# Query projected with its features on partitions, its scaled sum formed by ScalarE in four blocks

## What was changed

The projection swaps its operands: the weight block is loaded and the turned x moves through, so q comes out with features on partitions, in four blocks of 128 columns. ScalarE, in four instructions with a bias for each partition, takes it from PSUM; the high and low parts are written straight to `qT`, and the transposing transfer of q goes. The scores keep high and low parts apart: four column blocks of three passes, for two halves of the partitions, 128 columns each, against keys that are masked by head (the other head's 32 rows are zero). These keys are made for one batch at a time, by two instructions each of ScalarE and VectorE and one copy by ScalarE, in place of 8 stacking transfers in the setup and two copies a batch.

```diff
-            "Wq": ins["L0_xattn_Wq"][query_order].T, "bq": ins["L0_xattn_bq"][query_order],
+            "Wq": ins["L0_xattn_Wq"][query_order].T, "bq": ins["L0_xattn_bq"][query_order].reshape(-1, P).T,
# SyncE
-            def stack_keys():
-                ...
-            def turn_q(b, t):
-                due(sp, (q_lo, at(b, t) + 1),
-                    (s_made, at(b, t) - 1), alone=True)
-                sp.dma_start_transpose(qT[:, t % 2], q_parts[:, t % 2]...)
# GpSimd
             def q_rest(b, t):
                 due(pool, (q_hi, at(b, t) + 1), alone=True)
-                parts_of = q_parts[:, t % 2].rearrange("p g u a d -> p a (g u) d")
-                rest(parts_of[:, LOW], q_sum[:, t % 2].rearrange("p (h d) -> p h d", d=HD),
-                     parts_of[:, HIGH]).then_inc(q_lo, 1)
+                rest(qT[:, t % 2, LOW].rearrange("p c n -> p (c n)"), q_sum[:, t % 2],
+                     qT[:, t % 2, HIGH].rearrange("p c n -> p (c n)")).then_inc(q_lo, 1)
# ScalarE
+            def keys_high(b, t):
+                ...
+                due(act, (s_made, at(b, t) - 4))
+                for u in range(HPC // 2):
+                    act.activation(batch_keys[:, 0, HIGH, :, u], key_batches[:, :, b + t // TPB], ACT.Identity,
+                                   bias=0.0, scale=key_gains[:, u:u + 1]).then_inc(keys_hi, 1)
+            def copy_keys(b, t):
+                due(act, (s_made, at(b, t) - 4))
+                due(act, (keys_lo, 2 * b + 2))
+                act.activation(batch_keys[:, 1], batch_keys[:, 0], ACT.Copy).then_inc(keys_copied, 1)
+            def take_q(b, t):
+                ...
+                due(act, (q_made, at(b, t) + 1))
+                due(act, (q_lo, at(b, t) - 1))
+                for c in range(C):
+                    last = act.activation(q_sum[:, t % 2, P * c:P * c + P], ps_q[:, P * c:P * c + P], ACT.Identity,
+                                          bias=bq_cols[:, c:c + 1], scale=factors[:, QUERY:QUERY + 1])
+                last.then_inc(q_kept, 1)
             def q_high(b, t):
                 due(act, (q_kept, at(b, t) + 1))
-                due(act, (q_turned[t % 2], rounds(b, t) * 16))
-                high(q_parts[:, t % 2, :, :, HIGH]..., q_sum[:, t % 2]...).then_inc(q_hi, 1)
+                due(act, (s_made, at(b, t) - 1))
+                high(qT[:, t % 2, HIGH].rearrange("p c n -> p (c n)"), q_sum[:, t % 2]).then_inc(q_hi, 1)
             step = staged((-5, first_norm), (-1, place_keys), (1, exponentials), (1, p_high), (-5, n1_high), (6, second_norm),
-                          (6, n2_high), (3, o_high), (-2, q_high))
+                          (6, n2_high), (-2, take_q), (3, o_high), (-2, q_high))
# VectorE
-            def take_q(b, t):
-                ...
-                dve.scalar_tensor_tensor(out=q_sum[:, t % 2], in0=ps_q[:], scalar=factors[:, QUERY:QUERY + 1], in1=bq_rows[:],
-                                         op0=ALU.mult, op1=ALU.add).then_inc(q_kept, 1)
-            step = staged((-7, stat1), (8, result), (1, maximum), (1, shift), (3, reciprocals), (-2, take_q),
-                          (3, take_o), (4, o_rest), (5, residual), (-7, moments1), (1, p_rest), (5, stat2),
+            step = staged((-7, stat1), (8, result), (1, maximum), (1, shift), (3, reciprocals),
+                          (3, take_o), (4, o_rest), (5, residual), (-1, next_keys), (-7, moments1), (1, p_rest), (5, stat2),
                           (5, moments2))
# TensorE
             def scores(b, t):
-                due(pe, (q_turned[t % 2], rounds(b, t) * 16 + 16))
+                due(pe, (q_lo, at(b, t) + 1))
                 ...
-                for g in range(PAIRS):
-                    for kind in range(2):
+                for c in range(C):
+                    for i, (left, right) in enumerate(PASSES):
                         for half in range(2):
-                            last = pe.matmul(ps_s[:, half, KEYS * g:KEYS * g + KEYS], qT[of_head, t % 2, g],
-                                             batch_keys[of_head, t // 4 % 2, kind, g], ...)
+                            last = pe.matmul(ps_s[:, half, P * c:P * c + P].rearrange("p (u n) -> p u n", n=KEYS),
+                                             qT[of_pair, t % 2, left, c], batch_keys[of_pair, t // 4 % 2, right, c], ...)
             def queries(b, t):
                 ...
-                for c in range(C):
-                    for i, (left, right) in enumerate(PASSES):
-                        last = pe.matmul(ps_q[:], n1T[:, t % 2, left, c], WqT[:, right, c], ...)
+                for j in range(C):
+                    for c in range(C):
+                        for i, (left, right) in enumerate(PASSES):
+                            last = pe.matmul(ps_q[:, P * j:P * j + P], WqT[:, left, c, P * j:P * j + P], n1T[:, t % 2, right, c], ...)
```

More of the change, by code:

```diff
@@ L98, in sem @@
             return stack.enter_context(nc.semaphore(name))
-        key_stack = sb("key_stack", [P, 2, PAIRS, B * KEYS], F16)
-        batch_keys = sb("batch_keys", [P, 2, 2, PAIRS, KEYS], F16)
+        key_cols = sb("key_cols", [P, C, B * KEYS], F32)
+        batch_keys = sb("batch_keys", [P, 2, 2, C, HPC // 2, KEYS], F16)
         value_blocks = sb("value_blocks", [P, 2, B, PAIRS, VW], F16)
@@ L110, in xattn_ffn_kernel @@
         ident = sb("ident", [P, P], F32)
+        bq_cols = sb("bq_cols", [P, C], F32)
         bk_cols = sb("bk_cols", [P, C], F32)
+        head_mask = sb("head_mask", [P, HPC // 2], F32)
+        key_gains = sb("key_gains", [P, HPC // 2], F32)
         peaks = sb("peaks", [P, 3, 8], F32)
@@ L132, in xattn_ffn_kernel @@
         q_sum = sb("q_sum", [P, 2, D], F32)
-        q_parts = sb("q_parts", [P, 2, PAIRS, 2, 2, HD], F16)
-        qT = sb("qT", [P, 2, PAIRS, P], F16)
+        qT = sb("qT", [P, 2, 2, C, P], F16)
         kv_parts = ffn
@@ L199, in xattn_ffn_kernel @@
         query_ready = sem("query_ready")
-        kv_hi, kv_lo, keys_spread, values_spread = map(sem, ("kv_hi", "kv_lo", "keys_spread", "values_spread"))
-        filled, ones_set, ffn_hi, ffn_lo = map(sem, ("filled", "ones_set", "ffn_hi", "ffn_lo"))
+        v_hi, v_lo, keys_hi, keys_lo, keys_copied, values_spread = map(
+            sem, ("v_hi", "v_lo", "keys_hi", "keys_lo", "keys_copied", "values_spread"))
+        filled, ones_set, mask_set, ffn_hi, ffn_lo = map(sem, ("filled", "ones_set", "mask_set", "ffn_hi", "ffn_lo"))
         x_stats, x_moments, x_var_eps, x_rstd, x_shift, n1_made, n1_hi, n1_lo = map(
@@ L215, in xattn_ffn_kernel @@
         x_in, y_out = ([sem(f"{name}_{group}") for group in range(GROUPS)] for name in ("x_in", "y_out"))
-        n1_turned, q_turned, p_turned, o_turned, n2_turned = (
+        n1_turned, p_turned, o_turned, n2_turned = (
             [sem(f"{name}_{turn}") for turn in range(2)]
-            for name in ("n1_turned", "q_turned", "p_turned", "o_turned", "n2_turned"))
+            for name in ("n1_turned", "p_turned", "o_turned", "n2_turned"))
         def due(eng, *waits, alone=False):
@@ L295, in _ @@
             sp.dma_start(wq_raw.rearrange("p (c n) -> p c n", c=C), Wq.rearrange(weight_rows, p=P)).then_inc(wq_in, 16)
-            sp.dma_start(bq_rows[:], bq.partition_broadcast(P)).then_inc(bq_in, 16)
+            sp.dma_start(bq_cols[:], bq).then_inc(bq_in, 16)
             sp.dma_start(bk_cols[:], bk).then_inc(cols_in, 16)
@@ L323, in place_middle @@
                     sp.dma_start(mirror[0:1, which, 0], w_middle[1 - which:2 - which]).then_inc(middle_in, 16)
-            def stack_keys():
[L327 to L334, removed]
-            def turn_q(b, t):
-                due(sp, (q_lo, at(b, t) + 1),
-                    (s_made, at(b, t) - 1), alone=True)
-                sp.dma_start_transpose(qT[:, t % 2], q_parts[:, t % 2].rearrange("p g u a d -> p (g u a d)")).then_inc(q_turned[t % 2], 16)
             def turn_n2(b, t):
@@ L387, in turn_p @@
                                        prob_parts[:, t % 2].rearrange("p a f -> p (a f)")).then_inc(p_turned[t % 2], 16)
-            step = staged((-8, load), (8, store), (4, turn_o), (-4, turn_n1), (-1, turn_q), (6, turn_n2),
+            step = staged((-8, load), (8, store), (4, turn_o), (-4, turn_n1), (6, turn_n2),
                           (1, turn_p))
@@ L400, in _ @@
             step(0, -2)
-            stack_keys()
             step(0, -1)
@@ L436, in _ @@
             pool.memset(value_blocks[:].rearrange("p a b g w -> p (a b g w)").bitcast(F32), 0.0).then_inc(filled, 1)
-            pool.memset(key_stack[:, 1].rearrange("p g n -> p (g n)").bitcast(F32), 0.0).then_inc(filled, 1)
+            pool.memset(head_mask[:], 0.0).then_inc(filled, 1)
             pool.wait_ge(filled, 3)
+            for h in range(HPC):
+                pool.memset(head_mask[HD * h:HD * h + HD, h % 2:h % 2 + 1], 1.0).then_inc(mask_set, 1)
+            pool.wait_ge(mask_set, HPC)
             for head in range(2):
@@ L629, in take_key @@
```

(89 more changed lines are left out.)

4 lines of the change are left out of this document (removed).

## The computation

```python
def _xattn(query, key, value, ...):          # query: layernorm(x), key = value = ctx
    q = query @ Wq.T + bq;  k = key @ Wk.T + bk;  v = value @ Wv.T + bv
    # 16 heads of 32 features
    scores = jnp.einsum('bqhd,bkhd->bhqk', q, k) / np.sqrt(32)
    out = jnp.einsum('bhqk,bkhd->bqhd', softmax(scores), v)
    return out.reshape(B, -1, 512) @ Wo.T + bo
x = x + _xattn(_layernorm(x), ctx, ctx, ...)
x = x + real(ifft(fft(_layernorm(x)) @ w)) + bias     # folded by the kernel into one 512 x 512 matrix
```

## The kernel as it stood

| what | before |
|---|---|
| device time, median of 3 (lowest to highest) | 723.38 us (723.01 to 724.85) |
| the profiled execution: own time, span | 725.81 us, 724.0 us |
| PE busy, weight loads | 650.6 us (90%), 340.4 us (47%) |
| DVE / ACT / POOL busy | 620.6 (86%) / 423.0 (58%) / 590.9 (82%) us |
| DMA queue q1, share of 16 engines' span | 96.3% |
| chain that ended last, by engine | SPq 23%, DVE 19%, PE 18%, DMA 14%, issue 14%, POOL 7%, ACT 3% |
| idle of PE before the forward product (L1231) | 28.3 us, 25.4 of it until DMA n2T<-n_parts |
| exponential (L693), its high part (L699), mean | 1149 ns, 1057 ns (128x1024) |
| high part of 512 columns (L584), second norm (L675), mean | 622 ns, 800 ns (128x512) |
| VectorE waiting for loaded rows (L948) | 40.0 us idle, 36.6 of it until DMA rows<-in_x_dram |

### Its profile

One profiled execution on the slowest core, in us unless ns is written; L12 is line 12 of the kernel. 1 busy time (PEld: TensorE's weight loads), 2 busy tenths in 40 slices (PEclk: granted clock), 3 DMA queues, 4 the chain that ended last, 5 costly groups with the idle time before them and its releaser, 6 DMA issues.

```text
span 724.0 us, 18241 instructions
## 1 busy us (share of the span) xinstructions
PE 650.6 (90%) x6108; PEld 340.4 (47%) x6108; DVE 620.6 (86%) x911; ACT 423.0 (58%) x562; POOL 590.9 (82%) x664
## 2 busy tenths in 40 slices
PE   2884878798999999999999999999999999999886
PEld 2662664353444444444454444444444444454442
DVE  4676889998788999998999888989898999988962
ACT  3534765656456666665566766566666656655521
POOL 3777875988787889899898999899989998985563
PEclk9998889999999999999999999999999999999999
DMA  8683577999999999999999999999999999999983
GB/s 322 228 201 81 96 145 147 176 202 206 195 207 218 222 221 218 217 212 219 219 224 214 221 219 221 201 219 218 222 215 219 216 207 223 187 207 186 189 170 97
DMA packets 418598, 145.26 MB, mean 201 GB/s; under 512 B 405122, under 2 KB 406786, under 8 KB 418308
## 3 DMA queue, kind: packets, MB, share of 16 engines
q1 hardware_dynamic: 418564, 144.83, 96.3%
HBM read 25.77 MB, written 16.78 MB: 59 GB/s over the span
## 4 chain that ended last, share of the span: by engine, by line
SPq 23%; DVE 19%; PE 18%; DMA 14%; issue 14%; POOL 7%; ACT 3%; DVEq 1%; POOLq 0%; ACTq 0%
DMA rows<-in_x_dram 9%; PE ps_ffn L1231 5%; PE ps_proj L1220 5%; PE ps_q L1195 5%; SPq L386 5%; DMA n2T<-n_parts 5%; DVE o_parts L798 4%; SPq L372 4%; SPq L340 4%; SPq L379 4%; DVE most L936 3%; SPq L346 3%; POOL n_parts L445 2%; DVE rows L921 2%; DVE rows L984 2%
## 5 line engine op out<-in xcount | busy, mean ns | idle before, releaser
L1231 PE MATMUL ps_ffn<-ffn,n2T 128*128 128x512 f16 x768 | 178.1, 382 | 28.3 <-DMA n2T<-n_parts 25.4
L445 POOL TENSOR_TENSOR n_parts<-n,n_parts 128x512 f16<-128x512 f32 x128 | 155.7, 1233 | 41.2 <-ACT n_parts L584 41.2
L1220 PE MATMUL ps_proj<-WoT,oT 128*128 128x512 f16 x768 | 176.3, 379 | 5.4 <-DMA oT<-o_parts 4.3
L1195 PE MATMUL ps_q<-WqT,n1T 128*128 128x512 f16 x768 | 177.8, 381 | 2.7 <-DVE WqT L834 2.2
L693 ACT ACTIVATE prob<-shifted,factors 128x1024 f32<-128x1024 f32 x64 | 73.5, 1149 | 181.4 <-DVE shifted L942 181.4
L1231 PEld LDWEIGHTS ps_ffn<-ffn,n2T 128*128 128x128 f16 x768 | 71.2, 98 | 133.1 <-DMA n2T<-n_parts 38.5
L524 POOL TENSOR_TENSOR rows<-rows,bias_rows 128x512 f32 (+1 forms) x64 | 113.8, 1778 | 0.0
L1195 PEld LDWEIGHTS ps_q<-WqT,n1T 128*128 128x128 f16 x768 | 70.2, 98 | 83.4 <-issue 2.7
L1220 PEld LDWEIGHTS ps_proj<-WoT,oT 128*128 128x128 f16 x768 | 70.6, 98 | 82.2 <-DMA oT<-o_parts 6.3
L972 DVE SCALAR_TENSOR_TENSOR prob_parts<-prob,prob_parts 128x1024 f16<-128x1024 f32 x64 | 92.1, 1440 | 6.4 <-ACT prob_parts L699 6.3
L536 POOL TENSOR_TENSOR rows<-rows,bo_rows 128x512 f32 (+1 forms) x64 | 85.5, 1336 | 0.3
(11 more groups left out here) (121 smaller groups left out, 783.8 us busy)
## 6 DMA issues: line engine op xcount, KB each, us to landing
rows<-in_x_dram SPq DMA_DIRECT2D x32, 512.0 KB, 4.3
out_dram<-rows SPq DMA_DIRECT2D x31, 512.0 KB, 3.4
ctx_raw<-in_ctx_dram SPq DMA_DIRECT2D x1, 1024.0 KB, 5.3
weight_raw<-in_Wk_dram SPq DMA_DIRECT2D x1, 1024.0 KB, 7.7
ffn<-in_Wq_dram SPq DMA_DIRECT2D x1, 1024.0 KB, 9.9
ahead<-in_w_halves_dram SPq DMA_DIRECT2D x1, 1024.0 KB, 13.5
mirror<-in_w_halves_dram SPq DMA_DIRECT2D x1, 1024.0 KB, 15.6
weight_raw<-in_Wv_dram SPq DMA_DIRECT2D x1, 1024.0 KB, 11.4
```

What stands on the lines that cost most here:

```text
L445: return pool.tensor_tensor(to, whole, high, ALU.subtract)
L1195: last = pe.matmul(ps_q[:], n1T[:, t % 2, left, c], WqT[:, right, c], start=(c == 0 and i == 0), stop=(c == C - 1 and i == 2))
L1220: last = pe.matmul(ps_proj[:], oT[:, t % 2, left, c], WoT[:, right, c], start=(c == 0 and i == 0), stop=(c == C - 1 and i == 2))
L1231: last = pe.matmul(ps_ffn[:], n2T[:, t % 2, left, c], ffn[:, right, c], start=(c == 0 and i == 0), stop=(c == C - 1 and i == 2))
```

## A guess before measuring

TensorE and the transfer queue were taken to bound the steady stage together. About 7 us gained over 56 tiles by shorter stalls, and 2 us more in the setup, gave 715 us, range 705 to 730.

## Measured

The edit cost 3.7% of the run time.

The changed kernel takes 749.13 us (median of 4, 748.48 to 751.8) where the kernel before took 723.19 us in the same comparison: a ratio of 1.0372, 95% interval 1.0348 to 1.0396. It is slower by 26 us. The profiled execution has a span of 747.3 us, against 724.0.

The account below looks back on a forecast made before the run.

Parts of the forecast that it names:

- TensorE's own work for one tile, without waits: TensorE's undisturbed step in the loop: 9.18 us would become 9.4, query products about 0.1 more, scores 0.70 instead of 0.58.
- the 3 ns that a short product costs elsewhere: TensorE's short products: each was taken to cost some 3 ns over its columns, with its weights loading unseen.
- The setup would gain 2 us: Before the loop: q's transpose and the stacking of keys stood ahead of a transfer the folding waited on; 2 us gained.
- The waits for n2T: TensorE's forward products in the loop: with one 1.24 us transpose a tile gone, stalls would fall from 0.46 to 0.1 us.
- The gain of 7 us: Steady stage: if stalls fell to 0.1 us, a step would last 9.5 us and 56 tiles gain about 7 us.
- ScalarE's loop would close in 9.1 us: ScalarE's order per tile, q taken after the exponential and the next queries waiting: 9.1 us, just inside TensorE's 9.4.
- The four blocks: ScalarE's four added short instructions that take q from PSUM: 0.3 to 0.45 us each.
- The strongest way to the other side: Loop: VectorE's maximum late for loaded rows, q 0.6 us late each step, 9.9 us a tile, about 738 us; slower 0.29.

## Looking back

### Why the prediction was wrong

The forecast was 715 us, from 705 to 730, with a gain; the kernel took 749.13 us against 723.19, ratio 1.0372 (1.0348 to 1.0396). The main cause of the loss is a pair of hold-ups of TensorE in the loop over batches, one masking the other. ScalarE takes q behind the exponential, which waits for VectorE; and TensorE's larger loop body stops behind its branch. With the loop written out and q taken ahead of the exponential, the changed kernel took 725.81 us: the two are 23.3 of the 26 us. Their profiled executions differ by 24.2 us: 21.6 of these lie in the loop and 3.0 in the setup, and 0.3 are lost behind the loop. Against the kernel before, that form still needs 3.4 us more in the loop (470.1 us against 466.7) and 4.9 less in the setup.

Point by point:

- **TensorE's own work for one tile, without waits, would grow from 9.18 to 9.4 us.** It grew to 9.47. The query products take 2.69 us where 2.7 were expected; the scores 0.78 where 0.70 were. Before, 16 pairs of 64 columns took 0.58 us, 36 ns each and 9 over their columns; the forecast had carried over the 3 ns that a short product costs elsewhere. With 9 it would have had 0.76.
- **The setup would gain 2 us.** It gained 1.9, in part by luck: the scores of the first tile start 5.6 us earlier (58.33 us instead of 63.95), and on the way to the loop 3.7 us are lost again, in a stretch where the queries wait for `q_sum`, 13.8 us in the whole setup. With q taken ahead of the exponential the setup gains 4.9 us.
- **The waits for n2T, the turned second normalised x, would fall, since one of five transposes leaves the queue.** They fell, from 25.4 to 3.1 us in the page's row. But this says little in the changed kernel, where TensorE's new stops give the transposes time. With both hold-ups away, the mean step is 9.79 us, 0.32 above the undisturbed one, where 0.1 was expected; before, counted in the same way, it was 9.72, 0.54 above. The gain of 7 us that the sum rested on is thus not to be had even then: the stalls saved 0.22 us a step and TensorE's step grew by 0.29. The queue did not lose the whole 1.24 us of q's transpose either: from 220 to 600 us the other four last, on average, 6.27 us together in the kernel before and 6.76 us in this form.
- **ScalarE's loop would close in 9.1 us, just inside TensorE's step.** This step failed. The estimate took an ordinary step. Once in 8 steps VectorE also makes the next batch's keys, which the prediction left out; with TensorE's loop written out it came 4.7 us late to the maximum, and the queries waited 3.73 us for the q that ScalarE had not yet taken. Moving nothing but the taking of q ahead of the exponential gained 10.3 us (749.13 to 738.79) with the branch in place, 3.0 of them in the setup, and 27.4 us (753.25 to 725.81) without it. The four blocks themselves were sized rightly: 452 ns each, 1.49 us for the four.
- **The strongest way to the other side**, q taken 0.6 us too late in each step and 738 us for the kernel, was this same chain, but with the wrong trigger (waiting for loaded rows instead of the making of keys) and the wrong rhythm (one step in 8 is late, by far more). Slower had been given 0.29 in all.
- **What no sentence of the prediction had, and the sum so put at nothing:** the number of TensorE's instructions. Cutting queries into blocks of 128 columns adds 36 products and 36 weight loads to a step, and the scores drop 8 of each; the loop body grew from 1472 to 1920 matmuls and loads. Instruction packets rose from 19 to 75; the branch instruction lasted 4.3 to 5.0 us instead of 0.2, and TensorE stopped for 1.8 to 2.6 us behind it, with slow stretches in the next steps. The kernel before, with only its query products cut in four (2048 in the loop), took 780.26 us, and 752.24 us once its loop was written out: there the branch alone cost 28 us. In the changed kernel with the early taking, it cost 13.0 us (738.79 against 725.81).

Three things stay open. The kernel before with query products cut in four and no branch was still 29 us slower than the kernel before, with twice the waits for the same transposes and 67 packets of instructions instead of 19. In its trace the transposes of n2T that overlap such a packet last 2.07 us and the others 1.26, as in the kernel before. That the fetching slows them is thus likely, and no run isolates it. The size of the loop body from which the stops come was not searched for; it lies between 1472 and 1920 matmuls and weight loads here (1557 and 2007 instructions with the semaphore, register and branch instructions). And VectorE's two instructions for the keys take 2.4 to 2.6 us where the loop is written out and q taken late, against 1.2 to 1.4 us in the changed kernel; why is not known, and the 27.4 us of the late taking hold it.

### What to carry to other kernels

Count the instructions of the busiest engine as well as its busy time: query products cut in four cost 0.1 us in TensorE's step, but 29 us in the kernel with the loop written out, and 28 us more with the loop's branch. When work moves to an engine that runs in order, ask behind which wait it will stand in the worst step of the loop, not in an ordinary one; here the taking of the single PSUM buffer had to stand ahead of the exponential, which waits for a third engine. Where undoing one suspect changes nothing, undo the other as well before letting the first go: two hold-ups in one loop can each hide the other.

### What the runs showed of the hardware

- A stop of 2.6 us on TensorE was followed by a granted clock of 0.60 over the next 4.3 us; 48 query products took 4.48 us instead of 2.85. The wait of 3.7 us in the form with the loop written out was followed by the same (clock 0.65 over 4.6 us, 48 query products in 4.47 us). Each of these two cost some 1.6 us more than itself. Behind three shorter stops, of 1.8 to 1.9 us with a second one of 0.6 us, the clock stayed at 1.00, and yet 24 products of the values took 2.2 us instead of 0.89.
- TensorE's branch back lasted 0.21 to 0.24 us for a loop of 1557 instructions, and 4.3 to 5.0 us for one of 2007. For the first, the instruction queue q8 moved no packet once the loop had been gone through; for the second, some ten in each pass.
- Transposing transfers that overlapped an instruction packet lasted longer: 2.07 us against 1.26 for n2T in the kernel with query products cut in four and the loop written out.
- Two products on separate halves of the partitions with 64 columns each took 0.58 us for 16 pairs, and with 128 columns 0.78 us for 12 pairs: a quarter fewer products took longer, since the masked keys give each of them twice the columns.
- The transfer queue was busy 697 us for 144.83 MB in the kernel before (4.8 us a MB), 663 us for 126.21 MB in the changed one (5.3 us a MB). Taking away one of five transposes relieved it by 5%, not by the 13% of its bytes. Bytes do not set this time alone: it was 631 to 663 us in the five forms of the changed kernel that move the same 126.21 MB, and 766 us in the kernel before with query products cut in four.
